# AdaLN block with chunked linear attention on one core: first two chunks put in another order on three engines

## The chip, the cores and the metric

The kernel runs on one NeuronCore of a Trainium2 chip. The metric is the device time of one execution in microseconds; of several runs the median is given. Times inside an execution are counted in microseconds from the start of the span that the profiler recorded.

## What is computed

The input x has 2048 tokens of 512 channels. A modulation row comes from a small vector c; it is cut into six rows of 512. Attention is linear, in chunks, with a decay for each of 16 heads of 32 channels; the second half is a gated MLP with 4096 hidden channels, whose weights are 4-bit codes with scales.

```
mod = silu(c) @ wmod                      # sa, ca, ga, sb, cb, gb; |ga|, |gb| >= 0.25 ("guard")
h   = layernorm(x) * (1 + ca) + sa
q, k, v = split(h @ Wqkv + bqkv)
per chunk: scores = (q k^T) * mask;  o = scores v + (q * q_decay) S
           S = blk_decay * S + (k * k_decay)^T v
x   = x + ga * (o @ Wout + bout)
h   = layernorm(x) * (1 + cb) + sb
x   = x + gb * (gelu(h @ Wg) * (h @ Wu)) @ Wd
```

## The kernel before, in words

Each engine has its own hand-written program, and semaphores are the only order between them. A matmul in float32 accuracy is made from two float16 parts of each operand: a "hi" part, cast by ScalarE, and a "lo" part, the rest, subtracted by VectorE or GpSimd; `three` issues the three matmuls hi x hi, hi x lo, lo x hi.

Attention works in 16 chunks of 128 tokens. After a prologue (modulation, weight parts, the first two chunks' q, k and v) each engine runs `slot(n)` for n = 0 to 15. TensorE's slot n holds, in this order: `transpose_k(n)`, `scores(n)`, the output projection of the chunk before (`out_proj(n-1)`), `state_update(n)`, `read_out(n)`, `mod_columns` (n = 1), then q and k tiles of two later chunks (`qk_tile`, six in even slots, two in odd ones), two `v_tile`s (odd slots), and `ln1(n+4)`, the transposes of normalised x. After the slots the MLP runs for over 900 us.

Names that matter, with the lines of the profile:

- VectorE: `stats1`/`normalise1` (L772, L777, L785) give mean and variance and normalise chunk m; GpSimd's `ln1_rstd` (L372, L373) lies between them. `lo1(m)` (L799) is the lo part of the modulated chunk m, behind ScalarE's cast (L526), which is behind `modulate1`'s four activations (L522) and TensorE's `ln1(m)`. `v_out` (L853) evicts v. `guard` (L830 to L833) bounds the gate row. `decayed_k` (L883) makes `kd`. The mask product is L938; it ends the wait of the second half of `read_out`.
- "Folded rows": L947, four operations that multiply the output weight by the gate row, in place (`wo_f` counts them). ScalarE casts them to the hi part (`wo_hi`, L625), GpSimd subtracts the lo part (`wo_lo`, L449). `out_proj(0)` waits for all four lo parts, for `bias_done` (the bias row, L952 to L956), and, in `slot(1)`, for `kd_done` of chunk 1.
- `split_qk(v, i)` (L821, L825) scales and subtracts one q or k tile after ScalarE's `qk_out` (L577, L580). `scores(1)` waits for the sixth split of pair 1, `split_qk(1, 5)`.
- `mod_sum(j)` (L752 once, L754 three times) is one of six modulation rows: four terms, each over 128 x 512, each waiting for the one before by `dve_chain`. `mod_sum(3)` and `mod_sum(4)` feed the second layer norm.
- GpSimd's `state(n)` (L422, L425) carries the decayed state S into `Sc`; `read_out(n+1)` needs it.
- All of x, wmod and the output weight is loaded by SyncE's queue in the prologue.

Of the kernel before, what the change touches and what calls it, by code (L numbers as in the profile page):

```python
# [14 lines left out]
KT = D // P  # L15
# [4 lines left out]
NCH = N // C  # L20
# [43 lines left out]
def adaln_block_kernel(nc, x, wmod, cols, wqkv, bqkv, wout, bout, codes, scales, w0, out):  # L64
    with ExitStack() as ctx:
# [11 lines left out]
        wo_in = h2_f32[:, 6144:8192].rearrange("p (k n) -> p k n", k=KT)  # L77
# [8 lines left out]
        ga_bc = wa[:, 16384:17408].bitcast(F32)  # L86
# [264 lines left out]
        def _(pool):  # L351
# [15 lines left out]
            def ln1_rstd(m, count=1):  # L367

                pool.wait_ge(stats1_done, m + count)
                i = m % GC  # L370
                var = mv4.rearrange("p (c two) -> p two c", two=2)[:, 1, i:i + count]
                chained(TT(ve4[:, i:i + count], var, epsc4[:, 0:count], ALU.add))  # L372
                TT(rs4[:, i:i + count], ve4[:, i:i + count], epow4[:, 0:count], ALU.pow).then_inc(rstd1_done, count)  # L373
# [45 lines left out]
            def state(n):  # L419

                pool.wait_ge(Sc_done, n + 1)
                chained(TT(Sd[:, :], Sc[:, n % 2, :], sdec[:, :], ALU.mult))  # L422
                pool.wait_ge(kv_done, n + 1)
                wait(pool, av_mm, n)
                TT(Sc[:, (n + 1) % 2, :], Sd[:, :], kv[:, :], ALU.add).then_inc(Sc_done, 1)  # L425
# [8 lines left out]
            def slot(n):  # L434

                pre, odd = divmod(n - PRE_SLOT, 2)
                if odd and 0 <= pre < GU:
                    pre_sums(pre)
                if not odd and 0 < pre <= GU:
                    pool.wait_ge(qk_lo, (n // 2 + 1) * 8 + KT)  # L440
                    pre_lo(pre - 1)
                if n > 1:
                    token_sums(n - 2)
                if n + 5 < NCH:
                    ln1_rstd(n + 5)
                if n == 0:
                    for k in range(KT):
                        pool.wait_ge(wo_hi, k + 1)
                        TT(wo_hl[:, 1, k, :], wo_in[:, k, :], wo_hl[:, 0, k, :], ALU.subtract).then_inc(wo_lo, 1)  # L449
                if n < NCH - 1:  # L450
                    state(n)
                if n > 0:
                    ln2_rstd(n - 1)

# [52 lines left out]
        def _(act):  # L507
# [65 lines left out]
            def qk_out(v, i):  # L573

                act.wait_ge(qk_mm, v * 8 + i + 1)
                tile = B[i % 4][:, 0:UT]
                nc.scalar.activation(tile, tile, ACT.Identity, bias=bqk[:, i:i + 1],  # L577
                                     scale=1.0 / W_SCALE).then_inc(qk_done, 1)
                act.wait_ge(qk_done, v * 8 + i + 1)
                nc.scalar.copy((qT, kT)[i // KT][:, 0, i % KT, v % 2 * UT:(v % 2 + 1) * UT], tile).then_inc(qk_hi, 1)  # L580
# [38 lines left out]
            def slot(n):  # L619

                pre, odd = divmod(n - PRE_SLOT, 2)
                if n == 0:
                    for k in range(KT):
                        act.wait_ge(wo_f, k + 1)
                        nc.scalar.copy(wo_hl[:, 0, k, :], wo_in[:, k, :]).then_inc(wo_hi, 1)  # L625
                if 4 <= n + 3 < NCH:
                    modulate1(n + 3)
                if n > 1:
                    if n == 2:
                        act.wait_ge(col_done, 2)  # L630
                    modulate2(n - 2)
                if odd and 0 <= pre < GU:
                    pre_hi(pre)
                if n == NCH - 2:
                    act.wait_ge(v_mm, NCH)
                    unit_hi(0, GU, wa)
                if n < NCH - 1:
                    act.wait_ge(kv_mm, n + 1)
                    act.wait_ge(Sc_done, n + 1)
                    nc.scalar.copy(kv[:, :], B[5][:, 0:KT * HD]).then_inc(kv_done, 1)  # L640
                if n > 1:
                    hi2(n - 2)
                att_hi(n)
                if n == 4:
                    mod_rows(1)
                if n < NCH - 2:
                    for i in (range(0, 6), range(6, 8))[n % 2]:
                        qk_out(n // 2 + 1, i)

            for n in range(NCH):  # L650
                slot(n)
# [59 lines left out]
        def _(dve):  # L711
# [55 lines left out]
            def stats1(m, count=1):  # L767

                dve.wait_ge(in_x[m // 2], 16)
                for c in range(m, m + count):  # L770
                    i = c % GC
                    ins = V.bn_stats(stat4[:, 6 * i:6 * i + 6], xrow(c))  # L772
                link0(ins)
                V.memset(tick_x, 0.0)
                for c in range(m, m + count):
                    i = c % GC
                    V.bn_aggr(mv4[:, 2 * i:2 * i + 2], stat4[:, 6 * i:6 * i + 6]).then_inc(stats1_done, 1)  # L777
# [50 lines left out]
            def guard(g_bc, sign, size):  # L828

                V.tensor_scalar(sign, g_bc[:, :], 0.0, 2.0, ALU.is_ge, ALU.mult)  # L830
                link0(V.scalar_tensor_tensor(size, g_bc[:, :], -1.0, g_bc[:, :], ALU.mult, ALU.max))
                link0(V.tensor_scalar(size, size, 0.25, None, ALU.max))
                V.scalar_tensor_tensor(g_bc[:, :], sign, -1.0, size, ALU.add, ALU.mult).then_inc(gates_done, 1)  # L833
# [83 lines left out]
            normalise1(2)  # L917
            normalise1(3)
            split_qk(0, 7)
            dve.wait_ge(mod_row, 1)  # L920
            guard(ga_bc, ht2[0], ht2[1])
            dve.wait_ge(in_rows, 32)
            v_out(0)
            lo1(2)
            stats1(4)
            v_out(1)
            lo1(3)
            normalise1(4)

            def slot(n):  # L930

                pre, even = divmod(n - PRE_SLOT, 2)
                if n < NCH - 1:
                    decayed_k(n)
                dve.wait_ge(sc_mm, n + 1)
                if n == 0:
                    dve.wait_ge(mask_done, R)
                V.tensor_tensor(pr[:, :], low_banks, mask[:, :], ALU.mult).then_inc(pr_done, 1)  # L938
                if 4 <= n + 3 < NCH:
                    lo1(n + 3)  # L940
                if n == NCH - 1:
                    lo2(n - 3)
                if n == 0:
                    dve.wait_ge(gates_done, 1)
                    dve.wait_ge(in_wout, 16)
                    for k in range(KT):
                        V.scalar_tensor_tensor(wo_in[:, k, :], wo_in[:, k, :], W_SCALE, ga_bc[:, :], ALU.mult,  # L947
                                               ALU.mult).then_inc(wo_f, 1)
                    att_lo(0)
                    for i in range(KT):  # L950
                        split_qk(1, i)
                    V.tensor_tensor(bga, bga, ga_bc, ALU.mult).then_inc(gates_done, 1)  # L952
                    dve.wait_ge(gates_done, 2)
                    dve.wait_ge(wo_f, KT)
                    link0(V.tensor_scalar(bias16, bga, W_SCALE * ATT_SCALE, None, ALU.mult))
                    V.scalar_tensor_tensor(bias16[64:P, :], bga[64:P, :], W_SCALE * ATT_SCALE, bias16[64:P, :], ALU.mult,  # L956
                                           ALU.subtract).then_inc(bias_done, 1)
                    for i in range(KT, 6):
                        split_qk(1, i)
                if n + 5 < NCH:  # L960
                    stats1(n + 5)
                if n > 0:
                    residual(n - 1)
                if n + 5 < NCH:
                    normalise1(n + 5)
                if n > 0:
                    ln2_normalise(n - 1)
                if n > 0:
                    att_lo(n)
                if n == 5:  # L970
                    dve.wait_ge(mod_row, 2)
                    guard(gb_bc, gt[0], gt[1])
                if 1 < n < NCH - 2:
                    lo2(n - 2)
                if 0 < n < NCH - 2:
                    v = n // 2 + 1
                    for i in (range(0, 6), range(6, 8))[n % 2]:
                        split_qk(v, i)
                if n in (0, 1, 3):
                    mod_sum((3, 4, 0, 5)[n])  # L980
                if even == 0 and 0 <= pre <= GU:
                    pre_decode(pre)
                if n < NCH - 2 and n % 2 == 1:
                    v_out(n + 1)
                    v_out(n + 2)
                if n == 1:
                    columns(1)
# [408 lines left out]
```

## Time and profile before

| | us |
|---|---|
| median of 3 runs | 1222.12 (1221.21 to 1222.95) |
| the profiled execution, its own time | 1221.19 |
| its span | 1219.0 |
| prologue and slots | about the first 285 |
| MLP | about 285 to 1219 |

TensorE was granted 0.994 of its full clock over the span. A row of the timeline gives the start, the length from the start of the first to the end of the last of the instructions that are merged in it, the engine and the line. Operations of VectorE overlap by some 0.07 us, so the distance of two starts is a little less than a duration.

### The profile page before, as it was taken

How to read it: one execution, taken by the hardware profiler on the slowest of the kernel's cores; microseconds unless marked ns; L12 is line 12 of the kernel's file. 1: busy time of each engine (PE TensorE's matmuls, PEld its weight loads, DVE VectorE, ACT ScalarE, POOL GpSimd, SP SyncE). 2: the span in 40 equal slices, each digit the busy share in tenths (PEclk: the TensorE clock that was granted, in tenths of full speed). 3: DMA queues.
4: the chain of work that ended last, by engine and by line, in shares of the span. 5: the costliest groups of instructions: out<-in, count | busy, mean ns of one | idle time of the engine just before them, and what ended most of it. 6: DMA issues, size and time to landing. Idle time of an engine off the chain costs nothing.

```text
span 1219.0 us, 26696 instructions
## 1 busy us (share of the span) xinstructions
PE 1183.7 (97%) x10638; PEld 863.1 (71%) x10638; DVE 923.5 (76%) x1397; ACT 593.8 (49%) x1095; POOL 340.4 (28%) x395
## 2 busy tenths in 40 slices
PE   5879999999999999999999999999999999999998
PEld 4647677776777777777777777777777777777775
DVE  8878888778788578857875887688668857885556
ACT  7515556654555445545544554454444444544433
POOL 1132354444343025204510441153024303520000
PEclk9989999999999999999999999999999999999999
DMA  9400111123011001101110010011001101100001
GB/s 349 152 1 3 37 50 47 50 64 142 19 36 35 18 19 41 45 2 36 34 37 10 29 43 24 19 35 35 20 19 35 41 12 36 34 1 1 35 34 69
DMA packets 26200, 53.31 MB, mean 44 GB/s; under 512 B 2032, under 2 KB 4080, under 8 KB 25840
## 3 DMA queue, kind: packets, MB, share of 16 engines
q1 hardware_dynamic: 26096, 51.93, 12.7%
q8 instruction: 65, 1.06, 0.3%
q14 instruction: 39, 0.32, 0.1%
HBM read 44.06 MB, written 7.86 MB: 43 GB/s over the span
## 4 chain that ended last, share of the span: by engine, by line
PE 90%; DVE 6%; ACT 1%; POOL 1%; issue 1%; POOLq 0%; DVEq 0%; ACTq 0%
PE banks L1276 48%; PE banks L1089 13%; PE banks L1091 12%; PE banks L1090 12%; DVE mp L938 2%; PE banks L1207 1%; PE banks L1213 1%; PE banks L1081 1%; DVE wa L799 1%; PE banks L1195 1%; DVE wa L811 0%; POOL wb L449 0%; PE banks L1076 0%; PE banks L1168 0%; DVE wb L825 0%
## 5 line engine op out<-in xcount | busy, mean ns | idle before, releaser
L1276 PE MATMUL banks<-h,wa 128*128 (+1 forms) x2688 | 299.0, 273 | 0.2 <-DVE mp L1035 0.2
L1276 PE MATMUL banks<-h,wb 128*128 (+1 forms) x2688 | 298.8, 273 | 0.3 <-issue 0.3
L1276 PEld LDWEIGHTS banks<-h,wb 128*128 128x128 f16 x2688 | 262.8, 98 | 38.3 <-issue 1.3
L1276 PEld LDWEIGHTS banks<-h,wa 128*128 128x128 f16 x2688 | 262.9, 98 | 37.7 <-issue 0.7
L1023 DVE TENSOR_TENSOR banks<-banks,mp 128x512 f32<-128x512 f32 x64 | 44.7, 698 | 163.4 <-ACT mp L674 163.4
L1043 DVE TENSOR_TENSOR mp<-mp 128x512 f16<-128x512 f32 x128 | 152.8, 1220 | 3.3
L432 POOL TENSOR_TENSOR wb<-ht,wb 128x896 f16<-128x896 f32 (+1 forms) x48 | 85.1, 1795 | 137.6 <-ACT wb L594 137.6
L683 ACT ACTIVATE mp<-banks 128x512 f32<-128x512 f32 x128 | 70.9, 597 | 100.5 <-DVE banks L1025 100.5
L1028 DVE SCALAR_TENSOR_TENSOR mp<-mp,banks 128x512 f32<-128x512 f32 x128 | 82.2, 684 | 46.4 <-ACT mp L683 46.4
L393 POOL TENSOR_TENSOR ht<-ht 128x256 f32<-128x256 f32 x28 | 20.3, 725 | 305.0 <-DVE ht L867 305.0
L674 ACT COPY mp<-banks 128x512 f32<-128x512 f32 x64 | 37.5, 585 | 130.1 <-PE banks L1276 130.1
L700 ACT CAST mp<-mp 128x512 f16<-128x512 f32 x128 | 78.9, 617 | 41.7 <-DVE mp L1035 41.4
L432 POOL TENSOR_TENSOR wa<-ht,wa 128x896 f16<-128x896 f32 (+1 forms) x40 | 68.6, 1735 | 104.0 <-ACT wa L594 104.0
L1089 PE MATMUL banks<-wa 128*128 128x256 f16 (+1 forms) x320 | 95.4, 298 | 2.1 <-DVE wa L900 2.1
L1089 PE MATMUL banks<-wa,mp 128*128 128x512 f16 x256 | 97.0, 379 | 0.0
L1090 PE MATMUL banks<-wa,mp 128*128 128x512 f16 x256 | 97.0, 379 | 0.0
L1091 PE MATMUL banks<-wa,mp 128*128 128x512 f16 x256 | 97.0, 379 | 0.0
L1089 PE MATMUL banks<-wb,mp 128*128 128x512 f16 x256 | 97.0, 379 | 0.0
L1090 PE MATMUL banks<-wb,mp 128*128 128x512 f16 x256 | 97.0, 379 | 0.0
L1091 PE MATMUL banks<-wb,mp 128*128 128x512 f16 x256 | 97.0, 379 | 0.0
L1090 PE MATMUL banks<-wa 128*128 128x256 f16 (+1 forms) x320 | 95.4, 298 | 0.0
L1091 PE MATMUL banks<-wa 128*128 128x256 f16 (+1 forms) x320 | 95.4, 298 | 0.0
(164 smaller groups left out, 1826.3 us busy)
## 6 DMA issues: line engine op xcount, KB each, us to landing
stage<-codes SPq DMA_DIRECT2D x48, 256.0 KB
stage<-scales SPq DMA_DIRECT2D x48, 256.0 KB
h<-wmod SPq DMA_DIRECT2D x6, 1024.0 KB, 13.0
xs<-x SPq DMA_DIRECT2D x8, 512.0 KB, 12.7
out<-xs SPq DMA_DIRECT2D x16, 256.0 KB, 2.2
wa<-w SPq DMA_DIRECT2D x2, 1792.0 KB, 7.7
h<-wqkv SPq DMA_DIRECT2D x3, 1024.0 KB, 14.3
w<-wb SPq DMA_DIRECT2D x4, 448.0 KB, 3.1
```

The source lines that it names most:

```text
L432: TT(lo, unit_f32(wf, i, part), hi, ALU.subtract).then_inc(wlo_done, 1)
L674: nc.scalar.copy(V_sb, B[2]).then_inc(V_saved, 1)
L683: nc.scalar.activation(halves(T[b]), gate_of[b], ACT.Square, scale=1.0 / W_SCALE).then_inc(sq_done, 1)
L700: nc.scalar.copy(zhl[:, j % 2, b, 0, :].rearrange("p (q h u) -> p h q u", q=GC, h=2), T[b].rearrange("p (h q u) -> p h q u", h=2, q=GC)).t ...
L938: V.tensor_tensor(pr[:, :], low_banks, mask[:, :], ALU.mult).then_inc(pr_done, 1)
L1023: V.tensor_tensor(B[3], B[3], V_sb, ALU.add).then_inc(V_added, 1)
L1028: V.scalar_tensor_tensor(halves(T[b]), halves(T[b]), 1.0 / GELU_B, gate_of[b], ALU.add, ALU.mult).then_inc(u_done, 1)
L1043: V.tensor_tensor(zhl[:, j % 2, b, 1, :].rearrange("p (q h u) -> p h q u", q=GC, h=2), T[b].rearrange("p (h q u) -> p h q u", h=2, q=GC), ...
L1089: T_.matmul(out_, whi, mhi, start=start, stop=False)
L1090: T_.matmul(out_, whi, mlo, start=False, stop=False)
L1091: return T_.matmul(out_, wlo, mhi, start=False, stop=stop)
L1276: ins = T_.matmul(out_, w[ws], h[hs], start=start and m == 0 and th == 0 and k == 0, stop=False, skip_group_check=True)
```

## The change

It touches the end of the prologue and slots 0 and 1.

- VectorE, prologue: `v_out(0)` and `lo1(2)` now come ahead of `guard`; `stats1(4)`, `lo1(3)` and `normalise1(4)` leave the prologue.
- VectorE, slot 0: `decayed_k(0)`, then `lo1(3)`, then the mask product, then `stats1(4)`, the folded rows, `normalise1(4)`, `att_lo(0)`. The four terms of `mod_sum(3)` stand one by one behind the first four splits. The fifth split stands ahead of the bias row. `stats1(5)` and `normalise1(5)` move to slot 1, ahead of those of chunk 6.
- ScalarE, slot 0: the four casts of the output weight stand two and two behind the first and the second `qk_out`, and no longer at the slot's start.
- GpSimd, slot 0: `state(0)` ahead of the output weight's lo parts; `ln1_rstd(5)` moves behind them, to slot 1.

```
@@ GpSimd, slot(n)
-                if n + 5 < NCH:
+                if n == 1:
+                    ln1_rstd(5)
+                if 0 < n < NCH - 5:
                     ln1_rstd(n + 5)
+                if n < NCH - 1:
+                    state(n)
                 if n == 0:
                     for k in range(KT):
                         pool.wait_ge(wo_hi, k + 1)
                         TT(wo_hl[:, 1, k, :], wo_in[:, k, :], wo_hl[:, 0, k, :], ALU.subtract).then_inc(wo_lo, 1)
-                if n < NCH - 1:
-                    state(n)
@@ ScalarE, slot(n)
-                if n == 0:
-                    for k in range(KT):
-                        act.wait_ge(wo_f, k + 1)
-                        nc.scalar.copy(wo_hl[:, 0, k, :], wo_in[:, k, :]).then_inc(wo_hi, 1)
...
                         qk_out(n // 2 + 1, i)
+                        if n == 0 and i < 2:
+                            for k in (2 * i, 2 * i + 1):
+                                act.wait_ge(wo_f, k + 1)
+                                nc.scalar.copy(wo_hl[:, 0, k, :], wo_in[:, k, :]).then_inc(wo_hi, 1)
@@ VectorE, slot(n)
                 if n == 0:
+                    stats1(4)
                     dve.wait_ge(gates_done, 1)
...
+                    normalise1(4)
                     att_lo(0)
                     for i in range(KT):
                         split_qk(1, i)
+                        mod_sum(3, range(i, i + 1))
                     V.tensor_tensor(bga, bga, ga_bc, ALU.mult).then_inc(gates_done, 1)
+                    split_qk(1, 4)
...
-                    for i in range(KT, 6):
-                        split_qk(1, i)
+                    split_qk(1, 5)
...
-                if n in (0, 1, 3):
-                    mod_sum((3, 4, 0, 5)[n])
+                if n in (1, 3):
+                    mod_sum((4, 5)[n // 2])
```

VectorE's program of before, from the last split of the prologue's pair to the folded rows (L947); the first four rows are `guard`, L883 is `decayed_k(0)`, L938 the mask product:

```order
L830 TENSOR_SCALAR ht<-wa 128x512 [waits mod_row]
L831 SCALAR_TENSOR_TENSOR ht<-wa 128x512
L832 TENSOR_SCALAR ht<-ht 128x512 [waits dve_chain]
L833 SCALAR_TENSOR_TENSOR wa<-ht 128x512 [waits dve_chain]
L853 SCALAR_TENSOR_TENSOR wb<-banks,bv_bc 128x512 [waits v_mm,in_rows]
L799 TENSOR_TENSOR wa<-banks,wa 128x4x128 [waits h1hi_done]
L772 BN_STATS small<-xs 128x6 [waits in_x2]
...
L853 SCALAR_TENSOR_TENSOR wb<-banks,bv_bc 128x512 [waits v_mm]
L799 TENSOR_TENSOR wa<-banks,wa 128x4x128 [waits h1hi_done]
L785 TENSOR_SCALAR ht<-xs,small 128x512 [waits lt1_done,rstd1_done]
L883 TENSOR_TENSOR kd<-banks,kdec 128x512 [waits kt_mm]
L938 TENSOR_TENSOR mp<-banks,mp 128x2048 [waits mask_done,sc_mm]
```

The same place of the changed kernel (lines of the new file: L855 `v_out`, L801 `lo1`, L832 to L835 `guard`, L885 `decayed_k`, L939 the mask product):

```order
L855 SCALAR_TENSOR_TENSOR wb<-banks,bv_bc 128x512 [waits v_mm,in_rows]
L801 TENSOR_TENSOR wa<-banks,wa 128x4x128 [waits h1hi_done]
L832 TENSOR_SCALAR ht<-wa 128x512 [waits mod_row]
L833 SCALAR_TENSOR_TENSOR ht<-wa 128x512
L834 TENSOR_SCALAR ht<-ht 128x512 [waits dve_chain]
L835 SCALAR_TENSOR_TENSOR wa<-ht 128x512 [waits dve_chain]
L855 SCALAR_TENSOR_TENSOR wb<-banks,bv_bc 128x512 [waits v_mm]
L885 TENSOR_TENSOR kd<-banks,kdec 128x512 [waits kt_mm]
L801 TENSOR_TENSOR wa<-banks,wa 128x4x128 [waits h1hi_done]
L939 TENSOR_TENSOR mp<-banks,mp 128x2048 [waits mask_done,sc_mm]
```

`lo1(2)` stands four operations earlier, and `lo1(3)` one operation later, behind `decayed_k(0)`.

VectorE of before, from the fourth split of slot 0 (L821, L825) to slot 1's `decayed_k` and mask product; L952 to L956 are the bias row, L752 and L754 `mod_sum(3)`:

```order
L821 TENSOR_TENSOR qd_odd<-banks,qdec 128x256 [waits qk_hi]
L825 TENSOR_TENSOR wb<-banks,wb 128x256
L952 TENSOR_TENSOR wa<-wa 128x512
L955 TENSOR_SCALAR wa<-wa 128x512 [waits wo_f,gates_done]
L956 SCALAR_TENSOR_TENSOR wa<-wa 64x512 [waits dve_chain]
L825 TENSOR_TENSOR wb<-banks,wb 128x256 [waits qk_hi] x2
L772 BN_STATS small<-xs 128x6 [waits in_x2]
...
L785 TENSOR_SCALAR ht<-xs,small 128x512 [waits lt1_done,rstd1_done]
L752 TENSOR_SCALAR stage<-h,small 128x512 [waits in_wmod0]
L754 SCALAR_TENSOR_TENSOR stage<-h,small,stage 128x512 [waits dve_chain] x3
L883 TENSOR_TENSOR kd<-banks,kdec 128x512 [waits kt_mm]
L938 TENSOR_TENSOR mp<-banks,mp 128x2048 [waits sc_mm]
```

The same place of the changed kernel, from the third split on (L823, L827 splits; L756 a term of `mod_sum(3)`):

```order
L823 TENSOR_TENSOR qd_odd<-banks,qdec 128x256 [waits qk_hi,dve_chain]
L827 TENSOR_TENSOR wb<-banks,wb 128x256
L756 SCALAR_TENSOR_TENSOR stage<-h,small,stage 128x512 [waits in_wmod0]
L823 TENSOR_TENSOR qd_odd<-banks,qdec 128x256 [waits qk_hi,dve_chain]
L827 TENSOR_TENSOR wb<-banks,wb 128x256
L756 SCALAR_TENSOR_TENSOR stage<-h,small,stage 128x512 [waits in_wmod0]
L956 TENSOR_TENSOR wa<-wa 128x512
L827 TENSOR_TENSOR wb<-banks,wb 128x256 [waits qk_hi]
L960 TENSOR_SCALAR wa<-wa 128x512 [waits wo_f,gates_done]
L961 SCALAR_TENSOR_TENSOR wa<-wa 64x512 [waits dve_chain]
L827 TENSOR_TENSOR wb<-banks,wb 128x256 [waits qk_hi]
L885 TENSOR_TENSOR kd<-banks,kdec 128x512 [waits kt_mm]
```

`decayed_k(1)` now stands directly behind the sixth split.

GpSimd of before in slot 0 (first two rows `ln1_rstd(5)`, then the output weight's lo parts, then `state(0)`):

```order
L372 TENSOR_TENSOR small<-small 128x1 [waits stats1_done,sdec_done]
L373 TENSOR_TENSOR small<-small 128x1 [waits pool_chain]
L449 TENSOR_TENSOR wb<-h,wb 128x512 [waits wo_hi] x4
L422 TENSOR_TENSOR Sd<-Sc,sdec 128x128 [waits Sc_done]
L425 TENSOR_TENSOR Sc<-Sd,kv 128x128 [waits kv_done,pool_chain]
```

And of the changed kernel (L453 the lo parts; the last row is `ln1_rstd(5)` of slot 1):

```order
L422 TENSOR_TENSOR Sd<-Sc,sdec 128x128 [waits Sc_done,sdec_done]
L425 TENSOR_TENSOR Sc<-Sd,kv 128x128 [waits kv_done,pool_chain]
L453 TENSOR_TENSOR wb<-h,wb 128x512 [waits wo_hi] x4
L372 TENSOR_TENSOR small<-small 128x1 [waits stats1_done]
```

The lo parts no longer stand behind a wait for `stats1(5)`. TensorE's and SyncE's programs are as before.

## Rows read from the trace of the kernel before

**Rows 1.** The page: busy time of the engines, share of the span.

```profile
PE 1183.7 (97%) x10638; PEld 863.1 (71%) x10638; DVE 923.5 (76%) x1397; ACT 593.8 (49%) x1095; POOL 340.4 (28%) x395
```

**Rows 2.** Waits of TensorE from 34 to 90 us: total, times, longest.

```profile
PE banks L1121 <- issue: 8.3, 1, 8.3
PE banks L1195 <- DVE kd L883: 2.4, 1, 2.4
```

**Rows 3.** The chain that ended last, from 58 to 90 us: start, length.

```profile
60.84 5.27 POOL wb L449 x4
66.11 2.21 issue
```

**Rows 4.** Timeline of TensorE: start, length, line [idle before].

```profile
57.70 0.61 PE L1168 MATMUL banks<-ident,wb 128*128 128x128 f16 x8
...
59.73 0.25 PE L1091 MATMUL banks<-wb 32*128 32x128 f16 x4
68.32 0.58 PE L1121 MATMUL banks<-wa,halves 128*128 128x512 f16 x1 [8.34 <-issue]
...
72.96 0.38 PE L1090 MATMUL banks<-wb,att_hl 128*128 128x512 f16 x1
73.18 0.38 PE L1091 MATMUL banks<-wb,att_hl 128*128 128x512 f16 x1
73.49 0.46 PE L1195 MATMUL banks<-wb,kd 128*32 128x32 f32 x32
```

**Rows 5.** Timeline of VectorE, prologue's end to slot 1.

```profile
37.36 0.41 DVE L830 TENSOR_SCALAR ht<-wa 128x512 f32<-128x512 f32 x1
...
39.48 0.68 DVE L853 SCALAR_TENSOR_TENSOR wb<-banks,bv_bc 128x512 f32<-128x512 f32 x1
40.08 0.68 DVE L799 TENSOR_TENSOR wa<-banks,wa 128x512 f16<-128x512 f32 x1
...
41.50 0.66 DVE L853 SCALAR_TENSOR_TENSOR wb<-banks,bv_bc 128x512 f32<-128x512 f32 x1
43.64 0.69 DVE L799 TENSOR_TENSOR wa<-banks,wa 128x512 f16<-128x512 f32 x1 [1.48 <-ACT wa L526]
...
45.30 2.28 DVE L938 TENSOR_TENSOR mp<-banks,mp 128x2048 f32<-128x2048 f32 x1
...
58.29 0.76 DVE L825 TENSOR_TENSOR wb<-banks,wb 128x256 f16<-128x256 f32 x2
...
67.43 0.68 DVE L883 TENSOR_TENSOR kd<-banks,kdec 128x512 f32<-128x512 f32 x1
```

**Rows 6.** Timeline of GpSimd in slot 0.

```profile
60.80 5.29 POOL L449 TENSOR_TENSOR wb<-h,wb 128x512 f16<-128x512 f32 x4
66.06 0.90 POOL L422 TENSOR_TENSOR Sd<-Sc,sdec 128x128 f32<-128x128 f32 x1
```

**Rows 7.** Timeline of ScalarE: the two casts that `lo1(2)` and `lo1(3)` wait for.

```profile
38.27 0.58 ACT L526 CAST wa<-banks 128x512 f16<-128x512 f32 x1
...
43.02 0.59 ACT L526 CAST wa<-banks 128x512 f16<-128x512 f32 x1
```

**Rows 8.** Waits of VectorE from 36 to 90 us: total, times, longest.

```profile
DVE qd_odd L821 <- ACT wb L580: 1.4, 3, 0.6
DVE att_hl L837 <- ACT att_hl L571: 1.3, 1, 1.3
```

**Rows 9.** Windows: length, busy time (x instructions) by engine, TensorE's granted clock, DMA share, GB/s.

```profile
45.30:59.05 13.75, 12.87 (x180) 11.02 (x180) 10.87 (x21) 8.64 (x21) 0.00 (x0) 0.88 0.01 2
...
62.16:67.43 5.27, 0.00 (x0) 0.00 (x0) 5.17 (x6) 0.00 (x0) 5.19 (x5) 0.55 0.00 0
68.32:73.49 5.17, 5.17 (x14) 1.68 (x14) 3.36 (x5) 0.00 (x0) 1.16 (x3) 0.55 0.00 0
80.90:83.66 2.76, 2.76 (x15) 1.26 (x13) 2.65 (x6) 0.00 (x0) 0.00 (x0) 1.00 0.00 0
```

**Rows 10.** Windows, same columns: the slots after the change's place.

```profile
76.00:285.00 209.00, 205.57 (x3078) 146.19 (x3079) 162.97 (x301) 113.37 (x258) 78.69 (x147) 1.00 0.16 55
```

More of the change, by code:

```diff
@@ L919, in _ @@
             split_qk(0, 7)
-            dve.wait_ge(mod_row, 1)
-            guard(ga_bc, ht2[0], ht2[1])
             dve.wait_ge(in_rows, 32)
@@ L924, in _ @@
             lo1(2)
-            stats1(4)
+            dve.wait_ge(mod_row, 1)
+            guard(ga_bc, ht2[0], ht2[1])
             v_out(1)
-            lo1(3)
-            normalise1(4)
             def slot(n):
@@ L934, in slot @@
                     decayed_k(n)
+                if n == 0:
+                    lo1(3)
                 dve.wait_ge(sc_mm, n + 1)
@@ L957, in slot @@
                                            ALU.subtract).then_inc(bias_done, 1)
-                    for i in range(KT, 6):
-                        split_qk(1, i)
-                if n + 5 < NCH:
+                    split_qk(1, 5)
+                if n == 1:
+                    stats1(5)
+                if 0 < n < NCH - 5:
                     stats1(n + 5)
@@ L963, in slot @@
                     residual(n - 1)
-                if n + 5 < NCH:
+                if n == 1:
+                    normalise1(5)
+                if 0 < n < NCH - 5:
                     normalise1(n + 5)
```

## The prediction

> **What bounds the kernel now.** I read the page first: TensorE is busy for 97% of the span [rows 1], so time can be won almost only where TensorE stands idle or runs slowly. The waits of TensorE near the change name the place: one idle stretch of 8.3 us before L1121, the first matmul of `out_proj(0)`, and one of 2.4 us before `state_update(0)`, L1195 [rows 2]. The wait of 8.3 us has no releaser in the view, because several semaphores end it. The chain gives the second half: GpSimd's lo parts of the output weight, 5.27 us, and then 2.21 us without a name [rows 3]. The timelines resolve it. TensorE ends `scores(1)` at 59.98 and starts `out_proj(0)` at 68.32 [rows 4]. Two things are late. The lo parts run from 60.80 to 66.09 [rows 6]. `decayed_k(1)` starts only at 67.43 and ends at 68.11 [rows 5], 0.2 us before TensorE goes on, so it is what ends the wait; in front of it stands `mod_sum(3)`, which fills 62.16 to 67.43 [rows 9]. To repair only one of the two would leave most of the wait. A second loss follows: out_proj runs at a granted clock of 0.55, that is, most of it at 1.2 instead of 2.4 GHz, and takes 5.17 us [rows 9]. At full clock its matmuls start 0.22 us apart [rows 4], so 13 of them take some 2.8 us. The chip gave the low clock after TensorE had stood idle.
>
> **The change part by part.** All times below are those of the profiled execution.
>
> *Prologue's end.* Without `guard` in front, `v_out(0)` starts near 37.4 instead of 39.48 [rows 5]. `lo1(2)` then waits for ScalarE's cast, which ends at 38.85 [rows 7]; it runs 38.9 to 39.6, where it ended at 40.76. TensorE's `ln1(3)` waits for it, then the activations and the second cast. That cast started 2.3 us after `lo1(2)` ended and took 0.6 [rows 5, 7], so it now ends near 42.4 instead of 43.61. On VectorE `guard` takes 2.1 us (37.36 to 39.48 [rows 5]), so 39.5 to 41.6; `v_out(1)` ends near 42.3 against 42.16. `scores(0)` waits for it: TensorE became idle 2.4 us before 45.44, at 43.1 [rows 2, 5], and will at 43.2. `decayed_k(0)` takes 0.6 and `lo1(3)` 0.6 of VectorE's queue, so the mask product starts at 43.4 instead of 45.30, a shift of 1.9. This is not yet a gain of the kernel; it moves VectorE's list of slot 0 forward.
>
> *VectorE in slot 0.* From the mask product to the end of the sixth split there are 13.75 us, 45.30 to 59.05 [rows 5, 9], of which 1.3 and 1.4 are waits for ScalarE [rows 8]; 11.05 are work. The change adds `stats1(4)`, 0.8 (from 40.7 to the start at 41.50), and `normalise1(4)`, 0.5 (with `lo1(3)` and `decayed_k(0)`, 0.6 each, it fills 43.64 to 45.30) [rows 5]. It adds the four terms of `mod_sum(3)`: `mod_sum(4)` did the same work without GpSimd in 2.76 us, `mod_sum(3)` beside GpSimd in 5.27 [rows 9]. So the sixth split ends at 43.4 + 11.05 + 1.3 + 2.8 = 58.6 if nothing collides. The old waits fall away in the bulk: the folded rows now end near 48.9 and the attention's hi part, about 1.3 us behind the mask product's end at 45.7, is there before `att_lo(0)`; the q tiles start some 2 us earlier and ScalarE's evictions, with the four casts of 0.6 among them, stay just ahead of the splits.
>
> *The collision.* The lo parts run when the casts are made, from about 49.7 to 54.6 at 1.3 us each [rows 6], which covers two or three of the terms. `state(0)` falls on the folded rows; its first step took 0.90 us in company [rows 6]. The lowest cost is nothing, since a split may stand where GpSimd works; the highest is all four terms, 5.27 - 2.76 = 2.5, and 1.0 more on the folded rows. I take 1.6, for two terms and a little of the fold: the split then ends at 60.2, with bounds 58.6 and 62.1.
>
> The Trainium skill (SBUF — State Buffer, "Who interferes with whom") says that a VectorE instruction with two SBUF inputs contends with a GpSimd instruction that reads SBUF, and that one with at most one such input does not. By that rule the splits, whose first input is in PSUM, run free, and each term that meets a lo part is held. Held in all four places, the sum below gives 1216 where mine gives 1213.5.
>
> *What TensorE sees.* `scores(1)` starts behind the sixth split, at 60.25, about where it started before, and ends at 61.1 (59.05 to 59.98 before [rows 4, 9]). By then the lo parts are done, the bias row (in front of the split) is done, and `decayed_k(1)`, directly behind the split, takes 0.7. So `out_proj(0)` starts at 61.1 instead of 68.32. At full clock it ends at 63.9; VectorE's mask product (2.2) and `lo1(4)` (0.7) end at 64.0, and `state_update(1)`, which waits for `lo1(4)`, goes at 64.1. Before it went at 73.49 [rows 4].
>
> *The clock.* Before, out_proj lost 5.17 - 2.8 = 2.4 us to the low clock. TensorE still stands idle ahead of `scores(1)`: its `transpose_k(1)` ended at 58.3 [rows 4], now some 2.4 us earlier, near 55.9, so it is idle for 4.3 us against 8.3 before. The cost lies between nothing and 2.4; I take 1.2. `state_update(1)` starts at 65.3, and the gain is 73.49 - 65.3 = 8.2 us.
>
> *Covered parts.* `stats1(5)` and `normalise1(5)`, 1.3 us, now stand in slot 1, ahead of `residual(0)` and beside out_proj and read_out; who waits for them is `ln1(5)` behind both v tiles. If that cover were gone they cost 1.3. GpSimd's `ln1_rstd(5)` goes with them. `state(0)` ends earlier. DMA isn't touched: queue and waits of SyncE are the same, and the windows of slots 0 and 1 move next to nothing [rows 9], so the weight and modulation rows are there.
>
> **Does the gain stay?** After 76 us TensorE is busy for 205.57 of 209 us [rows 10], nothing there waits for a clock time, and the later loads are released by TensorE's and VectorE's own progress; the shift is passed on whole. The profiled execution gives 1221.19 - 8.2 = 1213.0. It lies 0.93 under the median of the runs; with half of that, my forecast is 1213.5.
>
> **Rivals.**
> 1. *Forecast*: out_proj starts at 60 to 61.5 and part of it is slow; gain 7 to 9.5, 1212.2 to 1215. Chance 0.55.
> 2. *Light collision, clock kept*: split at 59.6 or earlier and TensorE at full clock. `state_update(1)` at 63.4, bounded by mask product and `lo1(4)`; gain 10.1, with the split at 58.6 up to 11.1: 1210.5 to 1212. For it speaks that the idle stretch is half as long; against, that 2.4 us of idle before 45.44 were followed by a slow stretch too (clock 0.88 in the window from 45.30 [rows 9]). 0.17.
> 3. *Every term held*: the rule above, split at 62.1, `scores(1)` to 63.0, out_proj slow: 63.0 + 2.8 + 1.2 to 2.4 = 67 to 68.2, gain 5.3 to 6.5, about 1216. 0.17.
> 4. *The change doesn't do what it says*: the lo parts are late again, because the casts now wait behind q tiles. It decides when the last lo part ends after 61.1, its cast after 59.8; I place that cast near 52.2. Every microsecond beyond costs one; gain 2 to 5, 1217 to 1220. 0.06.
> 5. *Slower*: slot 1's VectorE list is 1.3 us longer ahead of `residual(0)` and everything behind it. If that lateness repeats in each of the 13 slots up to slot 13, by 0.85 us a slot, 11 us go and the kernel ends near 1225. Against it: VectorE has 46 idle us in those 209 [rows 10]. It decides above 0.63 us a slot. 0.02.
> The remaining 0.03 goes to no change.
>
> A measurement of this kernel tells about 0.2%, 2.4 us, from no change. Faster by more: 0.94; within: 0.04; slower: 0.02. The range takes in rivals 1 to 3: 1210.3 to 1217.
>
> **What would show it.** The changed profile should show `lo1(2)` near 39.6 and the mask product near 43.4; the lo parts on GpSimd ended by 56; the term durations, 0.5 to 0.8 alone and 1.3 held; `scores(1)` between 59 and 61.5, with `decayed_k(1)` done before it ends; no idle before L1121's counterpart; granted clock back at 1.00 within 4 us of 61. I am wrong if the sixth split ends after 62.5, if out_proj still waits, or if TensorE shows new waits after 70.

## The result, and the profile after

| | us |
|---|---|
| changed kernel, median of 4 runs | 1211.88 (1209.99 to 1213.34) |
| before, median of 4 runs | 1221.66 (1220.44 to 1222.95) |
| ratio | 0.9919, 95% interval 0.9899 to 0.9939 |
| profiled execution | 1213.03, span 1211.2 |

The change makes the kernel 9.8 us faster by the medians; the forecast median was 1213.5, range 1210.3 to 1217. The profiled execution's own time fell by 8.16 us, where 8.2 were forecast. TensorE did the same matmuls and stood idle less. The page and TensorE's waits from 34 to 90 us, against [rows 1, 2]:

```profile
PE 1181.2 (98%) x10638; PEld 861.8 (71%) x10638; DVE 921.0 (76%) x1397; ACT 593.6 (49%) x1095; POOL 340.5 (28%) x395
```

```profile
PE banks L1097 <- DVE wb L827: 3.7, 1, 3.7
PE banks L1097 <- DVE wb L855: 1.4, 1, 1.4
PE banks L1221 <- DVE mp L939: 0.6, 1, 0.6
PE banks L1203 <- DVE wa L801: 0.6, 2, 0.4
```

The wait of 8.3 us ahead of the first matmul of `out_proj(0)` (now L1129) is gone, and the one of 2.4 us ahead of `state_update(0)` (L1203) is down to 0.4. What is left, 3.7 us, lies ahead of `scores(1)` and ends with VectorE's sixth split. TensorE's timeline, against [rows 4]:

```profile
54.91 0.61 PE L1176 MATMUL banks<-ident,wb 128*128 128x128 f16 x8
59.21 0.32 PE L1097 MATMUL banks<-wb 32*128 32x128 f16 x4 [3.70 <-DVE wb L827]
...
60.63 0.61 PE L1129 MATMUL banks<-wa,halves 128*128 128x512 f16 x1
61.03 0.64 PE L1097 MATMUL banks<-wb,att_hl 128*128 128x512 f16 x1
...
64.43 0.46 PE L1203 MATMUL banks<-wb,kd 128*32 128x32 f32 x32
```

`scores(1)` starts within 0.1 us of where it did; `out_proj(0)` follows at once, at 60.63 instead of 68.32, and `state_update(1)` starts at 64.43 instead of 73.49: 9.06 us won by then. VectorE's timeline, against [rows 5], shows the list that sets `scores(1)`:

```profile
38.73 0.69 DVE L801 TENSOR_TENSOR wa<-banks,wa 128x512 f16<-128x512 f32 x1 [0.78 <-ACT wa L528]
...
43.25 2.28 DVE L939 TENSOR_TENSOR mp<-banks,mp 128x2048 f32<-128x2048 f32 x1
...
46.27 2.74 DVE L949 SCALAR_TENSOR_TENSOR h<-h,wa 128x512 f32<-128x512 f32 x4
...
50.79 1.33 DVE L754 TENSOR_SCALAR stage<-h,small 128x512 f32<-128x512 f32 x1
...
52.50 0.41 DVE L827 TENSOR_TENSOR wb<-banks,wb 128x256 f16<-128x256 f32 x1
52.83 0.86 DVE L756 SCALAR_TENSOR_TENSOR stage<-h,small,stage 128x512 f32<-128x512 f32 x1
...
54.40 0.86 DVE L756 SCALAR_TENSOR_TENSOR stage<-h,small,stage 128x512 f32<-128x512 f32 x1
...
55.97 0.74 DVE L756 SCALAR_TENSOR_TENSOR stage<-h,small,stage 128x512 f32<-128x512 f32 x1
...
58.73 0.42 DVE L827 TENSOR_TENSOR wb<-banks,wb 128x256 f16<-128x256 f32 x1
59.07 0.68 DVE L885 TENSOR_TENSOR kd<-banks,kdec 128x512 f32<-128x512 f32 x1
```

The mask product (L939) starts 2.05 us earlier; the terms L754 and L756 stand between the splits, the first beside GpSimd's lo parts at 1.33 us, the last alone at 0.74. GpSimd, against [rows 6]: the lo parts end at 54.71, 11.4 us earlier and well ahead of their use.

```profile
49.57 5.14 POOL L453 TENSOR_TENSOR wb<-h,wb 128x512 f16<-128x512 f32 x4 [0.25 <-ACT wb L650]
```

The windows (length, busy time by engine, granted clock, DMA share, GB/s) show the clock that TensorE had after its idle stretch, against [rows 9]:

```profile
58.00:60.00 2.00, 0.79 (x32) 0.79 (x36) 1.71 (x3) 0.00 (x0) 0.00 (x0) 0.76 0.00 0
60.00:62.00 2.00, 2.00 (x32) 0.98 (x22) 1.22 (x1) 0.00 (x0) 0.00 (x0) 0.50 0.00 0
62.00:64.00 2.00, 2.00 (x10) 0.88 (x9) 2.00 (x3) 0.00 (x0) 0.00 (x0) 0.88 0.00 0
```

The low clock covers `scores(1)` (59.21 to 60.6, 1.4 us instead of 0.9) and the first four matmuls of out_proj, which takes 3.8 us instead of 5.17 before and 2.8 at full clock: 1.5 us lost in TensorE's own work.

Does the gain stay? The chain that ended last shows the mask product of slot 2 and the last four accumulations of the MLP (start, length), first of before, then of the changed kernel:

```profile
88.49 2.29 DVE mp L938
...
1213.82 2.63 DVE xs L997 x4
```

```profile
79.43 2.29 DVE mp L939
...
1204.86 2.63 DVE xs L1005 x4
```

9.06 us at slot 2, 8.96 at the end. The span fell only by 7.8, since from the end of those accumulations to the span's end there are 2.6 us before and 3.7 after. In it SyncE waits for the last stores, first before, then after:

```profile
SPq L65 <- DMA out<-xs: 1.8, 1, 1.8
```

```profile
SPq L65 <- DMA out<-xs: 3.0, 1, 3.0
```

In the executions' own time this tail, from the end of the last accumulation on, is 4.7 us before and 5.5 after. So 0.8 of the 8.96 us are lost again; the tail is taken up at the end.

### The profile page after: what moved, and what is told of

Same layout as the page of the kernel before. It is cut to its first block, busy times and chain, and to the rows that moved or that the text cites. A ratio compares the mean times of both kernels' runs of the same rounds, so it can differ in the third digit from the quotient of the medians.

```text
span 1211.2 us, 26699 instructions
## 1 busy us (share of the span) xinstructions
PE 1181.2 (98%) x10638; PEld 861.8 (71%) x10638; DVE 921.0 (76%) x1397; ACT 593.6 (49%) x1095; POOL 340.5 (28%) x395
## 4 chain that ended last, share of the span: by engine, by line
PE 91%; DVE 6%; ACT 1%; issue 1%; POOL 0%; POOLq 0%; ACTq 0%
PE banks L1284 48%; PE banks L1097 13%; PE banks L1099 13%; PE banks L1098 13%; DVE mp L939 2%; PE banks L1221 1%; PE banks L1215 1%; PE banks L1089 1%; DVE wa L801 1%; PE banks L1203 0%; DVE stage L756 0%; PE banks L1084 0%; PE banks L1176 0%; DVE wb L827 0%; ACT banks L524 0%
```

## The experiments

The theory: `out_proj(0)` waits for the later of two lists, GpSimd's lo parts and VectorE's list up to `decayed_k(1)`; behind the wait TensorE also worked slowly for a while. Each ratio is to the kernel before on the same chip; differences between medians of runs made on different chips are rougher.

**One part alone: GpSimd's order.** The kernel before, with the edit below and with VectorE's `stats1(5)`, `normalise1(5)` in slot 1, since GpSimd's `ln1_rstd(5)` lies between them.

```
@@ GpSimd slot(n), before
-  if n + 5 < NCH: ln1_rstd(n + 5)
+  if n == 1: ln1_rstd(5)
+  if 0 < n < NCH - 5: ln1_rstd(n + 5)
+  if n < NCH - 1: state(n)
   if n == 0: ...                       # lo parts
-  if n < NCH - 1: state(n)
```

> The kernel before, with GpSimd's order of the change and chunk 5's stats and normalise in slot 1, and nothing else. Lo parts 48.9 to 54.2. mod_sum(3) then runs without GpSimd beside it, 2.8 instead of 5.3 us: 59.1 to 61.9, decayed_k(1) to 62.5, out_proj(0) near 62.6 instead of 68.3, part of it slow: gain 7, about 1214.6. Rival, that both parts are needed: within 0.2% of before, 1221.

Measured: 1214.75, ratio 0.9941 (0.9924 to 0.9957), 7.4 us under before's 1222.13. So this part alone brings three quarters of the gain. GpSimd and VectorE (this profiled execution took 1217.01, the longest of its four):

```profile
51.34 4.50 POOL L453 TENSOR_TENSOR wb<-h,wb 128x512 f16<-128x512 f32 x4
```

```profile
60.31 2.33 DVE L756 SCALAR_TENSOR_TENSOR stage<-h,small,stage 128x512 f32<-128x512 f32 x3
62.55 0.68 DVE L885 TENSOR_TENSOR kd<-banks,kdec 128x512 f32<-128x512 f32 x1
```

With the lo parts out of its way `mod_sum(3)` takes 2.8 us instead of 5.3. Ahead of it 3.2 us are gone: before, `stats1(5)`, a wait of 1.0 us for GpSimd's `rstd` of chunk 5 and `normalise1(5)` stood there.

```profile
58.97 0.68 DVE L772 BATCH_NORM_STATS2 small<-xs 128x6 f32<-128x512 f32 x1
...
60.87 1.37 DVE L785 TENSOR_SCALAR ht<-xs,small 128x512 f32<-128x512 f32 x1 [1.00 <-POOL small L373]
```

The sixth split ended 0.8 later here, so `decayed_k(1)` comes 4.9 us earlier, though it and `mod_sum(3)` keep their places in the list. Of the 5.7 us won behind the split, 2.5 are the lo parts beside `mod_sum(3)`, 1.0 the wait, and 2.2 VectorE's own work for chunk 5 that went to slot 1. The two late things were not independent. No run parts chunk 5's move from GpSimd's order; the split of the 5.7 us is read from the two traces.

**One part alone: the terms between the splits.** The kernel before, with `mod_sum(3, range(i, i + 1))` behind `split_qk(1, i)`.

> The kernel before, with mod_sum(3) between the splits and nothing else. VectorE's decayed_k(1) is then early, the lo parts stay behind stats1(5), which is later by the terms: lo parts about 62.6 to 67.9, out_proj(0) near 68, time within 0.1% of before (1221.5). Rival, that mod_sum(3) was the only wait: 1213 or so.

Measured: 1220.06, ratio 0.9986 (0.9977 to 0.9996): 2.1 us by the medians, 0.5 to 2.8 by the interval, a little more than the 0.1% expected. TensorE's wait and its releaser, GpSimd's lo parts, and TensorE's next matmul:

```profile
PE banks L1122 <- POOL wb L449: 5.6, 1, 5.6
```

```profile
63.26 4.68 POOL L449 TENSOR_TENSOR wb<-h,wb 128x512 f16<-128x512 f32 x4
```

```profile
67.99 0.61 PE L1122 MATMUL banks<-wa,halves 128*128 128x512 f16 x1 [5.56 <-POOL wb L449]
```

The view now names the releaser, which it could not before. In this profile, one of the longer executions (1222.03), `out_proj(0)` started 0.3 us earlier than before.

**GpSimd's order undone in the changed kernel,** and with it `stats1(5)` and `normalise1(5)` back in slot 0.

> The changed kernel, but GpSimd's order of slot 0 as before (ln1_rstd(5), lo parts, state(0)) and stats1(5), normalise1(5) back in slot 0; mod_sum(3) stays between the splits. If two engines were late, one repaired leaves the other: lo parts from 59.7 to 65, out_proj(0) near 65.1 and slow, about 1217.8. Rival, that VectorE's mod_sum(3) alone was the wait: as the changed kernel, 1212.

Measured: 1218.29, ratio 0.9973 (0.9964 to 0.9983). Lo parts 59.28 to 63.95, and TensorE waited for them; `out_proj(0)` had a granted clock of 0.58 over its 4.9 us. That is the theory's way, 0.5 above its number.

```profile
64.01 0.61 PE L1123 MATMUL banks<-wa,halves 128*128 128x512 f16 x1 [5.15 <-POOL wb L449]
```

The run also shows the terms without company, in the same place of the list:

```profile
49.95 0.48 DVE L752 TENSOR_SCALAR stage<-h,small 128x512 f32<-128x512 f32 x1
...
51.13 0.74 DVE L754 SCALAR_TENSOR_TENSOR stage<-h,small,stage 128x512 f32<-128x512 f32 x1
```

Mask product to sixth split took 14.7 us here (42.82 to 57.5) and 15.9 in the changed kernel (43.25 to 59.15): the collision costs 1.2.

**The prologue and the start of slot 0 undone.**

```
+            dve.wait_ge(mod_row, 1)
+            guard(ga_bc, ht2[0], ht2[1])
             v_out(0)
             lo1(2)
-            dve.wait_ge(mod_row, 1)
-            guard(ga_bc, ht2[0], ht2[1])
+            stats1(4)
             v_out(1)
+            lo1(3)
+            normalise1(4)
@@ slot(n), n == 0
-                    lo1(3)
...
-                    stats1(4)
...
-                    normalise1(4)
```

> The changed kernel, but the prologue's end and the start of slot 0 as before (guard first; stats1(4), lo1(3), normalise1(4) in the prologue). The mask product is at 45.3 again, but stats1(4) and normalise1(4) are off slot 0's list, 1.4 us: sixth split near 60.3, 1.1 later, time 1213. Rival, that the shift of 1.9 us is passed on whole: 1213.9. Rival, that these moves do nothing: 1212. TensorE should be slow again from 45.4 to 49.4, as before the change.

Measured: 1215.3, ratio 0.9955 (0.9939 to 0.9972), some 3.4 over the changed kernel, more than all three expectations. The mask product was at 45.28, `scores(1)` at 61.87, 2.66 later than with the change. I had let the two operations that leave slot 0's list count in full. But slot 0's q tiles also start later, behind a slow stretch after 47.6, and VectorE waited 1.8 us for ScalarE's eviction ahead of the first split, where with the change it had work.

**The terms together at slot 0's end, all else changed.**

> The changed kernel, but the four terms of mod_sum(3) stand together behind the sixth split (before's place), with all else changed. If the order of VectorE's list sets scores(1): sixth split near 56.2 instead of 59.15, terms 56.2 to 59.0 at 2.8 us in all since the lo parts have ended by then, decayed_k(1) to 59.6, out_proj(0) at 59.7 instead of 60.63, time 1210.4 to 1211.5. Rival, that putting the terms between the splits is what hides them: out_proj(0) later by the 3 us of the terms, about 1214.5.

Measured: 1212.23, ratio 0.9924 (0.9908 to 0.9941): no difference from the changed kernel that these runs can tell, where 1210.4 to 1211.5 were expected. The profiled execution took 1216.61, 4.4 above the median. In it `scores(1)` went at 57.11, but then TensorE waited 2.6 us, until `decayed_k(1)` behind the terms was done:

```profile
60.63 0.58 PE L1129 MATMUL banks<-wa,halves 128*128 128x512 f16 x1 [2.64 <-issue]
```

So `out_proj(0)` started as in the changed kernel, and it was slow throughout. The mask product was 0.5 later (43.75), behind a slow `scores(0)`, and so were the terms (from 56.97). Splitting `mod_sum(3)` into terms is not what the changed kernel gained by: the same work lies ahead of `decayed_k(1)` either way. The tail behind the last accumulation is 0.8 us shorter here (4.8), so the equal medians may hide as much in the slots.

**The terms where VectorE has slack.** `mod_sum(3)` behind `lo1(4)` in slot 1:

```
                 if 4 <= n + 3 < NCH:
                     lo1(n + 3)
+                if n == 1:
+                    mod_sum(3)
```

> The changed kernel, but mod_sum(3) stands together in slot 1 behind lo1(4), where VectorE has slack; nothing of it lies ahead of scores(1) any more. If TensorE's last wait of 3.7 us ahead of scores(1) is VectorE's list: sixth split near 56.2, out_proj(0) near 57.2, state_update(1) bounded by lo1(4) near 60.1 instead of 64.4, time near 1207.6. Rival, that slot 1 then becomes late (att_lo(1), mod_sum(4), mod_columns): half of it given back, near 1210.

Measured: 1208.79, ratio 0.9894 (0.9876 to 0.9913). TensorE:

```profile
56.29 0.26 PE L1098 MATMUL banks<-wb 32*128 32x128 f16 x4 [1.08 <-DVE wb L827]
57.10 0.39 PE L1130 MATMUL banks<-wa,halves 128*128 128x512 f16 x1
60.28 0.46 PE L1204 MATMUL banks<-wb,kd 128*32 128x32 f32 x32 [0.20 <-DVE wa L801]
```

All three as expected within 0.2 us, full clock throughout; the median is 1.2 over the expected one. Against the first profile of the changed kernel, which had lost 1.2 us to the low clock (see below), 4.15 us are won at `state_update(1)`; 3.8 are left at slot 2's mask product (75.64) and 3.0 at the last accumulations (1201.87). The second time, beside the changed kernel:

> mod_sum(3) in slot 1 behind lo1(4) again, beside the changed kernel. If its trace is right (state_update(1) 4.1 us earlier, 0.6 to 1 us of it given back at the end of slot 1 and ahead of the MLP): 3 us below the changed kernel, 1208.9. Rival, that its gain came from that chip: 1211 or more.

> The changed kernel as it is, beside the ones below on one chip: 1211.9, ratio 0.992.

Measured: 1208.07, ratio 0.9889 (0.9874 to 0.9904), against 1211.47, ratio 0.9916 (0.9902 to 0.9929): 3.4 us by the medians, though the intervals just touch. The two profiled executions differ by 1.95 us: 1.2 by the last accumulations (1202.13 against 1203.30), both with a full clock behind `scores(1)`, and 0.8 by a shorter tail (4.8 us of own time against 5.5). The profiled execution was the longest of this version's four, 1.45 above their median, which is the rest. This version is the best of the study, but not all of its lead comes from where the terms stand in the list.

**Filling TensorE's idle stretch.** The changed kernel and

```
                 if state:
                     transpose_k(n)
+                if n == 1:
+                    for _ in range(60):
+                        T_.matmul(B[7][:, 0:P], halves16[:, :], ident16[:, :], start=True, stop=True)
                 scores(n)
```

> The changed kernel with 60 matmuls of 128 x 128 float16 constants into a bank that nobody uses then, between transpose_k(1) and scores(1), some 3.4 us of TensorE's idle 3.7. They compute nothing that is read. If the low clock comes from the idle stretch: granted clock 1.00 from 54 to 66, scores(1) 0.9 instead of 1.4 us, state_update(1) at 63.0 (bounded by lo1(4)) instead of 64.4, time 1.4 less than the changed kernel, 1210.5. Rival, that the clock falls all the same: 1212.

> The changed kernel with 40 filler matmuls instead of 60, some 2.3 us, idle left 1.3 us. Clock stays at 1.00 from 54 to 66, state_update(1) near 63.5. Open: with 60, TensorE had waits without a releaser of 1.4 us near 626 and 0.7 near 857, where its loop turns, against 0.4 and 0 in the changed kernel, which ate the gain. If they come from where the loop lies in TensorE's instruction stream, they should change with the count; then 1210.5 to 1211. If they are part of any filler's cost they stay, and the time is 1213.

Measured: with 60, 1213.25, ratio 0.993 (0.9913 to 0.9946), above both numbers of the expectation; with 40, 1210.18, ratio 0.9906 (0.9891 to 0.9921), 1.3 us under the changed kernel beside it (1211.47), with intervals that overlap. In both the clock stayed at 1.00 from 54 to 66 us; `state_update(1)` started at 63.70 and 62.93. With 60 the lead at the start of the MLP (281.74 against 283.02) was lost later; TensorE's waits from 610 to 645 us, without a releaser:

```profile
PE banks L1287 <- issue: 1.4, 2, 1.1
```

and 0.7 more from 840 to 875. With 40 no wait from 300 to 1200 us is listed. So the waits change with the count. With 60 fillers one of the two DMA queues that carry instructions also moved 67 packets, with 40 and with none 65. Both agree with a cost of where the loop lies in the instruction stream; that is argued from two counts and not shown.

The changed kernel's second profile (f1) is the better witness on the clock. TensorE's timeline and two windows:

```profile
43.83 1.93 PE L1215 MATMUL banks<-ht,Sc 32*32 32x128 f32 x32
...
58.78 0.26 PE L1097 MATMUL banks<-wb 32*128 32x128 f16 x4 [2.69 <-DVE wb L827]
59.59 0.39 PE L1129 MATMUL banks<-wa,halves 128*128 128x512 f16 x1
62.77 0.46 PE L1203 MATMUL banks<-wb,kd 128*32 128x32 f32 x32 [0.20 <-DVE wa L801]
```

```profile
44.00:54.00 10.00, 10.00 (x127) 8.52 (x124) 9.84 (x19) 5.95 (x15) 6.59 (x7) 0.86 0.01 3
54.00:66.00 12.00, 9.11 (x188) 6.52 (x186) 11.32 (x24) 4.41 (x11) 3.97 (x8) 1.00 0.01 1
```

In this execution of the same program the slow stretch fell on `read_out(0)`, where VectorE's list hides it, and nothing was slow behind the idle stretch ahead of `scores(1)`: `state_update(1)` at 62.77, 1.66 earlier than in the first profile. Of these 0.43 lie ahead of `scores(1)`; from its start to `state_update(1)` it took 5.22 us in the first profile and 3.99 in this. So the low clock there costs 1.2 us or nothing from one execution to the next. Without it the two engines meet: TensorE waits 0.2 us for `lo1(4)`, the floor that the prediction named.

**ScalarE's casts back at the slot's start.**

> The changed kernel, but ScalarE's four casts of the output weight at the start of slot 0 as before. Casts 47.0 to 49.4, so the attention's hi part at 50.1 instead of 47.4, att_lo(0) 0.5 later, first split 0.8 later; lo parts 47.3 to 52.5, so they meet fewer terms: sixth split within 0.5 us of 59.15, time within 0.1% of the changed kernel. Rival, that interleaving the casts carries the gain: 2 us or more slower.

Measured: 1213.91, ratio 0.9938 (0.9922 to 0.9953), 2.4 us over the changed kernel beside it: the rival's number, so where the casts stand is part of the gain. The expectation missed a chain: in GpSimd's new order the lo parts stand behind `state(0)`, which waits for ScalarE's copy of kv, and that copy now stood behind the casts.

```profile
49.66 0.46 POOL L425 TENSOR_TENSOR Sc<-Sd,kv 128x128 f32<-128x128 f32 x1 [1.51 <-ACT kv L642]
50.07 5.14 POOL L453 TENSOR_TENSOR wb<-h,wb 128x512 f16<-128x512 f32 x4
```

The lo parts start no earlier than with the change and collide as before, while `att_lo(0)` waits 0.9 us: `scores(1)` at 59.71, 0.5 and 0.9 later than in the two profiles of the changed kernel, and slow behind it. `state_update(1)` came at 65.06 against 62.77 in the changed kernel's profile beside it, 0.9 for the list and the rest for the clock; why the medians differ as much, though the clock can fall either way in both, isn't shown.

## Why the prediction was right, step by step

- *Place and kind of the loss*: right. The wait ahead of `out_proj(0)` vanished and `scores(1)` stayed in place.
- *"To repair only one of the two would leave most of the wait"*: wrong for GpSimd's part. With chunk 5's move, which goes with it, it brought 7.4 of the 9.8 us. The statement took VectorE's lateness as its own, while 2.5 us of it were the lo parts beside `mod_sum(3)` [rows 9], 1.0 the wait for GpSimd's `rstd` of chunk 5, and 2.2 work for chunk 5 that left with the same edit. For the terms alone it held: some 2 us.
- *Prologue's end*: `lo1(2)` at 38.73 (38.9 forecast), mask product at 43.25 (43.4). Right; undone, it costs 3.4 us, more than its shift of 2.05.
- *VectorE's list in slot 0*: sixth split ended at 59.15, 60.2 forecast. The list was put 0.9 too long: without the collision it is at most 14.7 us, not 15.15, and the collision is 1.2 to 1.3, not 1.6. The terms took 3.8 us in all against 2.76 alone [rows 9], the folded rows 2.74 against 2.49, by their row in the timeline before:

```profile
47.50 2.49 DVE L947 SCALAR_TENSOR_TENSOR h<-h,wa 128x512 f32<-128x512 f32 x4
```

- *The port rule* of the Trainium skill (SBUF — State Buffer, "Who interferes with whom"): the splits ran at 0.41 to 0.42 us beside the lo parts, as the rule says, and terms with two SBUF inputs were held. But held terms took 0.86 us where 0.74 is the duration alone. The first term was the longest, 1.33 instead of 0.48, though it has one tensor input; the Trainium skill's statement on such instructions is for those outside the 2-port perf modes, a condition that the prediction left out. Rival 3, which took 1.31 for each, did not come.
- *The clock*: 1.2 us taken. In the first profile 1.5 us of TensorE's work, of which 1.2 reach `state_update(1)`, since at full clock it waits for `lo1(4)`; in the second nothing. The bounds held both. The step's reason, that a shorter idle stretch costs less, is not shown: the clock was kept after an idle stretch of 2.7 us in the second profile, and fell in that of the terms together, where TensorE waited 2.6 us.
- *Covered parts* in slot 1 cost nothing: 9.06 us are won at `state_update(1)` and 9.06 at slot 2's mask product.
- *The gain stays*: right up to the last accumulations, 8.96; behind them 0.8 us were lost, for which the prediction had no term. Rivals 4 and 5 did not show: the last cast was done near 51.8, and no new wait of TensorE stands after 70.
- *The sum*: 9.06 us against 8.2. `scores(1)` started 1.04 earlier than forecast (59.21 against 60.25), and from there to `state_update(1)` it took 5.22 us, not 5.05. So the mechanism held and the mis-sized term is VectorE's list. That the own time fell by 8.16 us, almost the 8.2 forecast, is luck: what the list gave too much, the tail took.
- *The rivals*: the first profile is the forecast's course, the second (f1) that of rival 2, with the clock kept. They are two courses of one program and not two theories. The median, 1211.88, lies below the forecast's own 1212.2 to 1215, in rival 2's stretch, and inside the range.

## What to carry to other kernels

When two engines are late for the same wait, ask first whether one is late because of the other: here moving GpSimd's lo parts out of VectorE's way, and chunk 5's work with its wait to the next slot, did most of the good. Cutting VectorE's sum into terms brought some 2 us alone and nothing that could be told on top of the rest. Work that is off the path belongs behind the operation on which the other engine waits, in the next slot where its engine has slack, and not merely between the operations of the list that sets the pace. An order on one engine can turn another's harmless place into a critical one, as the casts ahead of the copy of kv did.

## What the runs showed of the hardware

- The same program was granted the low clock over `read_out(0)` in one execution and over `scores(1)` in another; the two differ by 1.66 us at `state_update(1)`, 1.2 of it behind `scores(1)`.
- A lo part took 1.16 us alone and up to 1.61 beside VectorE's terms, and the terms were stretched at the same time.
- From the end of the last accumulation to the span's end the profiles show 2.5 to 2.6 us in all five in which `mod_sum(3)` stands in one piece (before, GpSimd's order alone, the terms together, both with the terms in slot 1). Where its terms stand between the splits it is 3.7 to 3.8 in six and 3.0 in two (the prologue undone, 60 fillers). In own time the tail is 5.5 us in those six and 4.7 to 4.8 in the other seven. The stores are the same. Of the two kernels that were profiled twice each showed the same tail both times, so this belongs to the kernel and not to the spread of its runs; what makes it is not shown.
- 60 instead of no extra matmuls near 56 us changed TensorE's waits without a releaser near 626 us from 0.2 or 0.4 (the two profiles without) to 1.4.
